# Landing waits for GpSimd's row scatters: inside a routing group, and between expert blocks

## The chip, the core and the metric

The kernel runs on one core of a Trainium2 chip. The metric is the device time of one execution in microseconds; before the change three runs gave 460.52, 463.66 and 467.50 us. One execution was profiled, and all rows below come from it. The core has TensorE (PE in the rows, PEld its weight loads), VectorE (DVE), ScalarE (ACT), GpSimd (POOL) and SyncE (SP, which here only starts DMAs). A "q" behind an engine's name is its sequencer, the part that reads the program, handles waits and passes work on.

## The reference

A graph attention layer over 128 graphs of 64 nodes, then a mixture of eight expert networks over the 8192 tokens, of which each token uses two:

```python
def _L0_gnn_ref(h, adj, W, a):
    Wh = jnp.matmul(h, W)
    e = e_src + jnp.swapaxes(e_dst, 1, 2)          # Wh @ a[:D], Wh @ a[D:]
    e = jnp.where(e > 0, e, ALPHA * e)
    alpha_w = jax.nn.softmax(jnp.where(mask, e, -jnp.inf), axis=-1)
    return jax.nn.elu(jnp.matmul(alpha_w, Wh))

def _L0_ffn_ref(x, Wg, bg, W1, b1, W2, b2):
    gate_scores = jnp.einsum('bsd,ed->bse', x, Wg) + bg
    topk_scores, topk_idx = jax.lax.top_k(gate_scores, K)      # K = 2 of E = 8
    topk_probs = jax.nn.softmax(topk_scores, axis=-1)
    ...
    for e in range(E):
        h = jax.nn.relu(jnp.einsum('bsd,hd->bsh', x, W1[e]) + b1[e])
        y = jnp.einsum('bsh,dh->bsd', h, W2[e]) + b2[e]
        out = out + combine[..., e:e + 1] * y

x = x + _L0_gnn_ref(_layernorm(x), adj, W, a)
x = x + _L0_ffn_ref(_layernorm(x), Wg, bg, W1, b1, W2, b2)
```

All sizes of a row are 128 (D), the hidden size of an expert is 512 (H).

## The kernel before

Each engine has its own program, written by hand; semaphores order the engines among each other. The work has three stages.

**Routing stage.** The 8192 tokens are cut into 16 groups of 512 (128 partitions with SUB = 4 tokens each). The groups run through a software pipeline of five steps: attention on TensorE, ScalarE and VectorE, the second norm, the gate, the choice of two experts, and at last the slot numbers. VectorE computes for every token and both of its experts a slot, a row number in the DRAM table `expert_slots`. A row there has 130 numbers: the 128 of the normed token, its weight (`WEIGHT`) and an id that says where the result belongs (`ID`). The row is put together in `rows0` or `rows1` (by turns, group by group): SyncE's `pass_on` copies the 128 numbers (L432, `rows<-xn` in the rows), VectorE writes the weight (L998, `first_weight`) and the id. GpSimd then scatters the group with eight indirect DMAs (L504), called dispatches here: k = 0 and 1 for the two experts, j = 0 to 3 for the four tokens of a partition, 128 rows of 520 bytes each. Every dispatch adds 16 to `rows_out0` or `rows_out1` when its rows have landed. Three others wait on that: `pass_on` before it refills the buffer, `first_weight` and `write_slots` (L868) on VectorE, each for the landing of the group two before.

**Expert stage.** The table is read back in blocks of 512 rows of one expert, block 0 on from when the first groups are in. A block is 24 matmuls of 512 columns and 8 transposes on TensorE (hi and lo halves of the weights and the activations), with ScalarE and VectorE between them. At a block's end VectorE multiplies the result by the tokens' weights into one of four buffers (`weigh`, L1122: `hrelu`, `hexp`, `u` and `xn` by turns, as ys[0] to ys[3]) and copies the ids (L1124, `ysi`). GpSimd's `send_rows` scatters the four rows of each partition into the DRAM table `moe_rows` with four more indirect DMAs (L521). `weigh` waits, before it reuses a buffer, for the landing of the sends from it, by `scattered0` to `scattered3`. There are 36 blocks here: 28 in a loop of seven turns over four buffers (`QUADS`), then pairs over the first two buffers and a rest of one or two. GpSimd sends block 0 only when all 16 groups are scattered.

**Tail.** SyncE reads `moe_rows` back, group by group, and VectorE, GpSimd and TensorE add it to x; ScalarE writes the output.

An instruction of GpSimd can wait for a semaphore, and its sequencer goes through the program in order; nothing behind a wait passes it.

Of the kernel before, what the change touches and what calls it, by code (L numbers as in the profile page):

```python
# [19 lines left out]
SUB = 4  # L20
# [12 lines left out]
BUFS = 4  # L33
QUADS = 7
# [41 lines left out]
def gnn_moe_kernel(nc, x, adj, w, wt, a, wg_t, bg, w1_t, b1_t, w2_t, b2_t, consts, out):  # L76
    ctx = ExitStack()
    with ctx:
# [3 lines left out]
        def sem(name):  # L82
            return ctx.enter_context(nc.semaphore(name))
# [116 lines left out]
        def moe_in(k, g):  # L200
            free = E if k == 0 else E - 1
            home = ((w1_raw, w2_raw), (w1_hi, w1_lo, w2_hi))[k][g // free][:, g % free]
            return home.bitcast(F32) if len(home.shape) == 2 else home.bitcast(F32).rearrange("p c d -> p (c d)")
# [130 lines left out]
        x_in, rows_out = ([sem(f"{n}{q}") for q in range(2)] for n in ("x_in", "rows_out"))  # L334
        scattered = [sem(f"scattered{b}") for b in range(BUFS)]
# [15 lines left out]
        def by_steps(eng, step, end=GROUPS + STAGES - 1):  # L351

            def at(t):
                step(t, [t - n if 0 <= t - n < GROUPS else None for n in range(STAGES)], t % 2, t // 2)

            for t in range(end):
                at(t)
# [5 lines left out]
        def pairs_and_rest(eng):  # L365

            eng.wait_ge(pairs_ok, 1)
            return [eng.value_load(until_i[0:1, E + n:E + n + 1], min_val=1, max_val=most) for n, most in ((0, 2 * E), (1, 2))]
# [15 lines left out]
        def sure_row(i):  # L384

            return i // 2 * CAP + i % 2 * GROUP
# [92 lines left out]
        @block.gpsimd  # L479
        def _(pool):  # L480
            nc.gpsimd.memset(adj_i[:, :], 0).then_inc(int_zeros, 1)
            nc.gpsimd.memset(pad_rows[:, :, :, :], 0.0).then_inc(row_zeros, 1)
            pool.wait_ge(c_cst, 16)
            pool.wait_ge(row_zeros, 1)
            nc.gpsimd.tensor_copy(pad_rows[:, 0, :, ID].bitcast(I32), cst[:, C_PAD:C_FULL]).then_inc(pads_ok, 1)
            nc.gpsimd.tensor_scalar(pad_rows[:, 1, :, ID].bitcast(I32), cst[:, C_PAD:C_FULL], float(GROUP), None, ALU.add).then_inc(pads_ok, 1)
            pool.wait_ge(pads_ok, 2)
            for q in range(2):
                pool.wait_ge(x_in[q], 16 * (GROUPS // 2))
            for i in range(SURE_BLOCKS):  # L490
                nc.gpsimd.dma_start(slots[sure_row(i):sure_row(i) + GROUP, :].rearrange("(p s) r -> p s r", s=SUB),
                                    pad_rows[:, i // 2 % 2, :, :]).then_inc(sure_out, 16)
            pool.wait_ge(sure_out, 16 * SURE_BLOCKS)

            def step(t, groups, q, m):
                gr = groups[4]
                if gr is not None:

                    pool.wait_ge(slot_ok, gr + 1)
                    pool.wait_ge(rowx_ok, 32 * (gr + 1))  # L500
                    pool.sem_inc(stood, 1)
                    for k in range(2):
                        for j in range(SUB):
                            nc.gpsimd.indirect_dma_start(  # L504
                                out=slots, out_offset=bass.IndirectOffsetOnAxis(
                                    ap=slot_i[q][:, k * SUB + j:k * SUB + j + 1], axis=0),
                                in_=rows[q][:, k, j, :], in_offset=None).then_inc(rows_out[q], 16)

            by_steps(pool, step)
            pairs, rest = pairs_and_rest(pool)  # L510

            def send_rows(i, b, landings=()):

                pool.wait_ge(ys_ok, i + (FIRST + 2))
                pool.sem_inc(stood, 1)
                for t in range(SUB):
                    if t == SUB // 2 and landings:
                        for of, sent in landings:
                            pool.wait_ge(scattered[of], sent * (16 * SUB))
                        pool.sem_inc(landed, 1)  # L520
                    nc.gpsimd.indirect_dma_start(  # L521
                        out=moe_rows, out_offset=bass.IndirectOffsetOnAxis(ap=ysi[b][:, t:t + 1], axis=0),
                        in_=ys[b][:, t, :], in_offset=None).then_inc(scattered[b], 16)

            def pool_sum(g):

                pool.wait_ge(moe_got[g], 16)
                x2 = x_all[:, g, :, :].rearrange("p s d -> p (s d)")
                nc.gpsimd.tensor_tensor(x2, x2, moe_in(0, g), ALU.add).then_inc(pool_sum_ok, 1)

            with pool.Fori(0, QUADS) as m:
                for b in range(BUFS):
                    send_rows(BUFS * m + b, b)
            for b in range(BUFS - 1):
                pool.wait_ge(scattered[b], QUADS * (16 * SUB))
            pool.sem_inc(landed, BUFS * QUADS - 1)
            with pool.Fori(0, pairs) as n:

                send_rows(2 * n + BUFS * QUADS, 0, ((3, QUADS), (1, n + QUADS)))
                send_rows(2 * n + (BUFS * QUADS + 1), 1, ((0, n + (QUADS + 1)),))  # L540
            with pool.Fori(0, rest) as r:
                send_rows(2 * pairs + r + BUFS * QUADS, 2, ((1, pairs + QUADS), (2, r + QUADS)))
            send_rows(2 * pairs + rest + BUFS * QUADS, 3)
            pool.wait_ge(scattered[2], (rest + QUADS) * (16 * SUB))
            pool.sem_inc(landed, 1)
            pool_sum(GROUPS - POOL_SUMS)
            pool.wait_ge(scattered[3], (QUADS + 1) * (16 * SUB))
            pool.sem_inc(landed, 1)
            for g in range(GROUPS - POOL_SUMS + 1, GROUPS):
                pool_sum(g)  # L550
# [984 lines left out]
```

## Time and profile before

| what | value |
|---|---|
| runs before, median (lowest to highest) | 463.66 us (460.52 to 467.50) |
| the profiled execution, its own time | 458.44 us |
| its span in the trace | 456.6 us |
| busy: TensorE, VectorE, ScalarE, GpSimd | 410.3, 359.4, 319.9, 285.9 us |
| mean granted TensorE clock | 0.968 of 2.4 GHz |
| DMA moved | 63.03 MB |

The span runs from the first to the last instruction; the execution's own time has 1.8 us more. The profiled execution lies 5.2 us below the median of the runs. Shares of busy time are means over stages with different limits, so the stages are read apart below: the routing stage ends near 215 us, the expert stage runs from about 176 to 430 us, and the tail follows. Times in rows are microseconds from the span's start, unless a column says nanoseconds.

### The profile page before, as it was taken

What the parts mean: (1) busy time and instruction counts of PE and PEld (TensorE: products, weight loads), DVE (VectorE), ACT (ScalarE), POOL (GpSimd) and SP (SyncE); (2) the same over time, 40 slices, a digit from 0 to 9 for tenths busy, and PEclk for the clock granted to TensorE, in tenths of its full rate; (3) what the DMA queues carried; (4) which work ended last, traced back from release to release, by engine and by line L of the source; (5) the groups of instructions that cost most, each with busy time, mean ns of one, the idle gap of its engine ahead of it and who ended that gap; (6) DMA issues with size and microseconds to landing.
All of it is one profiled execution on the core that took longest, in us unless ns stands there. A gap on an engine that the chain in (4) does not pass through costs nothing.

```text
span 456.6 us, 9056 instructions
## 1 busy us (share of the span) xinstructions
PE 410.3 (90%) x2231; PEld 309.2 (68%) x2246; DVE 359.4 (79%) x1410; ACT 319.9 (70%) x760; POOL 285.9 (63%) x292
## 2 busy tenths in 40 slices
PE   7889898889998887898989999999999999999950
PEld 3656666666666666686767877877887878888520
DVE  6479998999998898797778777796877768777924
ACT  2568888788888987577877676677767767877300
POOL 1030577777777777766377777776665656666670
PEclk9889999999999998799999999999999999999995
DMA  5589333333433344443423333342323233277699
GB/s 142 166 295 381 97 99 101 101 99 112 121 114 101 98 119 123 123 140 93 135 71 94 98 110 106 98 116 89 87 90 100 76 104 91 77 266 257 219 327 283
DMA packets 56291, 63.03 MB, mean 138 GB/s; under 512 B 7744, under 2 KB 40896, under 8 KB 56000
## 3 DMA queue, kind: packets, MB, share of 16 engines
q1 hardware_dynamic: 35728, 33.28, 24.7%
q0 software_dynamic: 9344, 20.10, 13.1%
q10 hardware_dynamic: 11184, 9.26, 6.7%
q8 instruction: 12, 0.20, 0.2%
q14 instruction: 23, 0.19, 0.2%
HBM read 27.28 MB, written 26.94 MB: 119 GB/s over the span
## 4 chain that ended last, share of the span: by engine, by line
PE 48%; DMA 20%; POOL 10%; DVE 7%; issue 7%; ACT 3%; SPq 3%; POOLq 0%; ACTq 0%; DVEq 0%
DMA rows<-xn 10%; POOL expert_slots L504 9%; PE bank L1433 7%; PE bank L1417 7%; PE bank L1430 7%; PE bank L1431 7%; DMA expert_slots<-rows,slot_i 7%; PE bank L1421 6%; PE bank L1418 6%; PE bank L1401 3%; PE bank L1409 3%; SPq L432 2%; DVE hl L1138 2%; POOL moe_rows L521 1%; DMA w_hi<-moe_rows 1%
## 5 line engine op out<-in xcount | busy, mean ns | idle before, releaser
L504 POOL DMA_INDIRECT expert_slots<-rows,slot_i x128 | 125.8, 983 | 54.7 <-issue 37.0
L696 ACT ACTIVATE yb<-bank,b_sb 128x512 f32<-128x512 f32 x36 | 24.8, 688 | 52.5 <-PE bank L1433 52.5
L1430 PE MATMUL bank<-hh,w_hi 128*128 128x512 f32 x144 | 60.9, 423 | 0.0
L1417 PE MATMUL bank<-xh,w_hi 128*128 128x512 f32 x144 | 58.9, 409 | 2.3 <-DVE w_lo L1100 1.5
L521 POOL DMA_INDIRECT moe_rows<-hrelu,ysi x40 | 41.8, 1045 | 27.1 <-issue 20.9
L1433 PE MATMUL bank<-hl,w_hi 128*128 128x512 f32 x144 | 58.2, 404 | 0.2
L1431 PE MATMUL bank<-hh,w_lo 128*128 128x512 f32 x144 | 57.7, 401 | 0.0
L1421 PE MATMUL bank<-xl,w_hi 128*128 128x512 f32 x144 | 57.2, 397 | 0.4 <-DVE xl L1107 0.4
L1418 PE MATMUL bank<-xh,w_lo 128*128 128x512 f32 x144 | 57.1, 397 | 0.0
L1131 DVE CAST hh<-z 128x512 fp32r<-128x512 f32 x36 | 17.0, 472 | 44.8 <-ACT z L686 44.5
L521 POOL DMA_INDIRECT moe_rows<-hexp,ysi x40 | 40.2, 1004 | 17.5 <-issue 10.1
L690 ACT ACTIVATE hh<-bank,b_sb 128x512 fp32r<-128x512 f32 x72 | 50.1, 697 | 0.0
L521 POOL DMA_INDIRECT moe_rows<-u,ysi x32 | 33.3, 1042 | 17.1 <-issue 8.2
L521 POOL DMA_INDIRECT moe_rows<-xn,ysi x32 | 33.5, 1047 | 12.8 <-issue 8.5
L1299 PE MATMUL bank<-mask_b,ident_b 128*128 128x512 bf16 x146 | 36.4, 378 | 0.7
L1417 PEld LDWEIGHTS bank<-xh,w_hi 128*128 128x128 f32 x144 | 27.4, 190 | 12.9 <-issue 6.4
L1433 PEld LDWEIGHTS bank<-hl,w_hi 128*128 128x128 f32 x144 | 27.3, 189 | 11.4 <-DVE hl L1138 4.8
L686 ACT ACTIVATE z<-bank,b_sb 128x512 f32<-128x512 f32 x36 | 24.8, 690 | 11.2 <-PE bank L1421 10.6
L1421 PEld LDWEIGHTS bank<-xl,w_hi 128*128 128x128 f32 x144 | 27.2, 189 | 7.2 <-DVE xl L1107 0.8
L1430 PEld LDWEIGHTS bank<-hh,w_hi 128*128 128x128 f32 x144 | 27.5, 191 | 5.7 <-DVE hh L1131 1.5
L1418 PEld LDWEIGHTS bank<-xh,w_lo 128*128 128x128 f32 x144 | 27.2, 189 | 5.8
L1431 PEld LDWEIGHTS bank<-hh,w_lo 128*128 128x128 f32 x144 | 27.5, 191 | 4.2
(166 smaller groups left out, 1048.2 us busy)
## 6 DMA issues: line engine op xcount, KB each, us to landing
rows<-xn SPq DMA_DIRECT2D x32, 256.0 KB, 3.3
xs<-expert_slots SPq DMA_DIRECT2D x27, 260.0 KB, 2.7
x_all<-x SPq DMA_DIRECT2D x16, 256.0 KB, 2.8
w_raw<-w_t SPq DMA_DIRECT2D x2, 2048.0 KB, 12.0
w_raw<-moe_rows SPq DMA_DIRECT2D x16, 256.0 KB, 4.3
out<-x_all ACTq DMA_DIRECT2D x16, 256.0 KB, 5.5
xs<-expert_slots ACTq DMA_DIRECT2D x11, 260.0 KB, 3.1
w_hi<-moe_rows SPq DMA_DIRECT2D x9, 256.0 KB, 4.1
```

The source lines that it names most:

```text
L504: nc.gpsimd.indirect_dma_start(out=slots, out_offset=bass.IndirectOffsetOnAxis(ap=slot_i[q][:, k * SUB + j:k * SUB + j + 1], axis=0), in_= ...
L521: nc.gpsimd.indirect_dma_start(out=moe_rows, out_offset=bass.IndirectOffsetOnAxis(ap=ysi[b][:, t:t + 1], axis=0), in_=ys[b][:, t, :], in_o ...
L686: nc.scalar.activation(hr[c], ps_h[c][:, :], ACT.Relu, bias=b1_sb[:, e, c:c + 1]).then_inc(r_ok, 1)
L690: nc.scalar.activation(hh[:, c, :], ps_h[c][:, :], ACT.Relu, bias=b1_sb[:, e, c:c + 1]).then_inc(hh_odd_ok, 1)
L696: nc.scalar.activation(yb[:, :], ps_y[:, :], ACT.Identity, bias=b2_sb[:, e:e + 1]).then_inc(yb_ok, 1)
L1299: nc.tensor.matmul(tiles(tile), ident_b[:, :], mask_b[:, :, :], start=True, stop=True)
L1417: nc.tensor.matmul(ps_h[c][:, :], w1_hi[:, e, chunk], xh[:, :], start=True, stop=False)
L1418: nc.tensor.matmul(ps_h[c][:, :], w1_lo[:, e, chunk], xh[:, :], start=False, stop=False)
L1421: nc.tensor.matmul(ps_h[c][:, :], w1_hi[:, e, chunk], xl[:, :], start=False, stop=True).then_inc(h_ps, 1)
L1430: nc.tensor.matmul(ps_y[:, :], w2_hi[:, e, c, :], hh[:, c, :], start=c == 0, stop=False)
L1431: nc.tensor.matmul(ps_y[:, :], w2_lo[:, e, c, :], hh[:, c, :], start=False, stop=False)
L1433: last = nc.tensor.matmul(ps_y[:, :], w2_hi[:, e, c, :], hl[:, c, :], start=False, stop=c == HC - 1)
```

## The change

GpSimd's program gets two kinds of waits; no other engine's program changes. In the routing stage the dispatches of k = 1 wait until the four of k = 0 of the same group have landed. In the expert stage a block's four sends wait until the four of the block before have landed; to that end the first turn of the loop of seven is written out, since block 0 has none before it. The pairs and the rest at the end stay as they are.

```diff
                     pool.sem_inc(stood, 1)
                     for k in range(2):
+                        if k > 0:
+                            pool.wait_ge(rows_out[q], 16 * SUB * (2 * (gr // 2) + 1))
                         for j in range(SUB):
                             nc.gpsimd.indirect_dma_start(
...
-            def send_rows(i, b, landings=()):
-
+            def send_rows(i, b, landings=(), before=None):
+
+                if before is not None:
+                    pool.wait_ge(scattered[(b - 1) % BUFS], before * (16 * SUB))
                 pool.wait_ge(ys_ok, i + (FIRST + 2))
...
-            with pool.Fori(0, QUADS) as m:
+            for b in range(BUFS):
+                send_rows(b, b, before=1 if b else None)
+            with pool.Fori(1, QUADS) as m:
                 for b in range(BUFS):
-                    send_rows(BUFS * m + b, b)
+                    send_rows(BUFS * m + b, b, before=m + 1 if b else m)
```

GpSimd's instructions for the first groups of the routing stage, before:

```order
L504 DMA expert_slots<-rows0,slot_i0 70656x130 [waits rowx_ok,sure_out,slot_ok]
L504 DMA expert_slots<-rows0,slot_i0 70656x130 x7
L504 DMA expert_slots<-rows1,slot_i1 70656x130 [waits slot_ok,rowx_ok]
L504 DMA expert_slots<-rows1,slot_i1 70656x130 x7
L504 DMA expert_slots<-rows0,slot_i0 70656x130 [waits slot_ok,rowx_ok]
```

The same groups on GpSimd now (`slot_ok` and `rowx_ok` say that a group's slots and copied rows are there):

```order
L506 DMA expert_slots<-rows0,slot_i0 70656x130 [waits rowx_ok,sure_out,slot_ok]
L506 DMA expert_slots<-rows0,slot_i0 70656x130 x3
L506 DMA expert_slots<-rows0,slot_i0 70656x130 [waits rows_out0]
L506 DMA expert_slots<-rows0,slot_i0 70656x130 x3
L506 DMA expert_slots<-rows1,slot_i1 70656x130 [waits slot_ok,rowx_ok]
L506 DMA expert_slots<-rows1,slot_i1 70656x130 x3
L506 DMA expert_slots<-rows1,slot_i1 70656x130 [waits rows_out1]
L506 DMA expert_slots<-rows1,slot_i1 70656x130 x3
```

Eight dispatches that stood in one run are now four, a wait for the landing of these four, and four more; between groups nothing is added.

GpSimd's loop over the expert blocks, before (one turn sends four blocks; `ys_ok` says that a block's rows are weighed):

```order
L531 ISA
L521 DMA moe_rows<-hrelu,ysi0 17408x128 [waits ys_ok]
L521 DMA moe_rows<-hrelu,ysi0 17408x128 x3
L514 REGISTER_ALU
L521 DMA moe_rows<-hexp,ysi1 17408x128 [waits ys_ok]
L521 DMA moe_rows<-hexp,ysi1 17408x128 x3
L514 REGISTER_ALU
L521 DMA moe_rows<-u,ysi2 17408x128 [waits ys_ok]
```

The same loop on GpSimd now, from its second turn on:

```order
L537 ISA
L518 ISA [waits scattered3]
L525 DMA moe_rows<-hrelu,ysi0 17408x128 [waits ys_ok]
L525 DMA moe_rows<-hrelu,ysi0 17408x128 x3
L517 ISA
L518 REGISTER_ALU [waits scattered0]
L525 DMA moe_rows<-hexp,ysi1 17408x128 [waits ys_ok]
L525 DMA moe_rows<-hexp,ysi1 17408x128 x3
L518 REGISTER_ALU [waits scattered1]
```

Ahead of each block's first send now stands a wait for the landing of the block before, and the sequencer works out the next block's number only behind it.

## Rows read from the trace of the kernel before

**Rows 1.** The page's costliest groups: busy us, mean ns, idle us before, releaser.

```profile
L504 POOL DMA_INDIRECT expert_slots<-rows,slot_i x128 | 125.8, 983 | 54.7 <-issue 37.0
```

**Rows 2.** Timeline of GpSimd: start, duration, instruction, idle before.

```profile
49.28 1.04 POOL L504 DMA_INDIRECT expert_slots<-rows,slot_i  x1 [14.67 <-DMA rows<-xn]
50.62 0.99 POOL L504 DMA_INDIRECT expert_slots<-rows,slot_i  x1 [0.30 <-issue]
...
69.94 0.96 POOL L504 DMA_INDIRECT expert_slots<-rows,slot_i  x1 [0.31 <-issue]
...
214.16 0.96 POOL L504 DMA_INDIRECT expert_slots<-rows,slot_i  x1 [0.30 <-issue]
223.49 1.07 POOL L521 DMA_INDIRECT moe_rows<-hrelu,ysi  x1 [8.37 <-issue]
...
388.69 0.96 POOL L521 DMA_INDIRECT moe_rows<-hrelu,ysi  x1 [1.24 <-DVE ysi L1124]
...
394.21 0.96 POOL L521 DMA_INDIRECT moe_rows<-hrelu,ysi  x1 [0.30 <-issue]
```

**Rows 3.** Chain that ended last, routing stage: start, us, what.

```profile
61.49 3.10 DMA rows<-xn
...
99.69 2.30 DMA expert_slots<-rows,slot_i
...
171.04 2.38 DMA expert_slots<-rows,slot_i
```

**Rows 4.** Timeline of VectorE, the weights' line L998.

```profile
102.08 0.18 DVE L998 RECIPROCAL rows<-gap 128x4 f32<-128x4 f32 x1
...
173.45 0.18 DVE L998 RECIPROCAL rows<-gap 128x4 f32<-128x4 f32 x1 [1.13 <-DMA expert_slots<-rows,slot_i]
...
185.08 0.18 DVE L998 RECIPROCAL rows<-gap 128x4 f32<-128x4 f32 x1 [0.64 <-DMA expert_slots<-rows,slot_i]
```

**Rows 5.** Fourth dispatches of groups 1 and 15, start to landing.

```profile
DMA to landing us min/median/max: 2.5/2.5/2.5
...
DMA to landing us min/median/max: 3.6/3.6/3.6
```

**Rows 6.** Timeline of GpSimd, pairs at the end of the expert stage.

```profile
399.37 1.00 POOL L521 DMA_INDIRECT moe_rows<-hexp,ysi  x1 [0.30 <-issue]
...
404.29 0.96 POOL L521 DMA_INDIRECT moe_rows<-hrelu,ysi  x1 [0.46 <-issue]
...
412.00 1.43 POOL L521 DMA_INDIRECT moe_rows<-hexp,ysi  x1 [0.30 <-issue]
...
417.50 0.96 POOL L521 DMA_INDIRECT moe_rows<-hrelu,ysi  x1 [0.62 <-issue]
```

**Rows 7.** The dispatches at 399.37 and 412.00, start to landing.

```profile
DMA to landing us min/median/max: 4.1/4.1/4.1
...
DMA to landing us min/median/max: 4.7/4.7/4.7
```

**Rows 8.** GpSimd's groups, 223 to 388.6 us, two of four; columns as in rows 1.

```profile
L521 POOL DMA_INDIRECT moe_rows<-xn,ysi x28 | 29.7, 1059 | 11.5 <-issue 7.3 <-DVE ysi L1124 4.2
...
L521 POOL DMA_INDIRECT moe_rows<-hexp,ysi x28 | 27.8, 992 | 12.0 <-issue 7.6 <-DVE ysi L1124 4.4
```

**Rows 9.** Sends into moe_rows, 300 to 386 us, start to landing.

```profile
DMA to landing us min/median/max: 2.2/2.4/3.6
```

**Rows 10.** Timeline of VectorE, weigh of blocks 4 and 30.

```profile
230.04 0.69 DVE L1122 TENSOR_TENSOR hrelu<-bank,meta 128x512 f32<-128x512 f32 x1 [4.05 <-DMA moe_rows<-hrelu,ysi]
...
400.06 0.68 DVE L1122 TENSOR_TENSOR hrelu<-bank,meta 128x512 f32<-128x512 f32 x1
```

**Rows 11.** Stretches: us; PE, PEld, DVE, ACT, POOL busy; PEclk; DMA share; GB/s.

```profile
10.00:20.00 10.00, 7.83 (x36) 5.21 (x36) 7.01 (x38) 4.80 (x15) 0.00 (x0) 0.83 0.57 167
...
60.00:140.00 80.00, 71.23 (x511) 52.70 (x518) 74.70 (x471) 65.95 (x221) 61.06 (x63) 1.00 0.36 107
...
220.00:240.00 20.00, 18.32 (x86) 13.32 (x86) 14.37 (x36) 15.68 (x28) 12.86 (x13) 1.00 0.24 74
...
320.00:360.00 40.00, 40.00 (x196) 32.08 (x195) 31.20 (x64) 29.49 (x49) 25.03 (x26) 1.00 0.30 89
```

## The prediction

> **What bounds the kernel now.** I read the costliest groups first, then GpSimd's own timeline, and last the rows of those who wait for it. GpSimd is busy 63% of the span, which suggests room. The timeline says otherwise: the 128 routing dispatches are the engine's largest group [rows 1], and they run back to back. From 49.28 to 214.16 lie 127 intervals [rows 2], 1.30 us each on average: about 0.96 of work and the 0.30 that stands ahead of every dispatch. Eight of them make 10.3 us a group.
>
> VectorE's line L998 of a group waits for the landing of the group two before. In the chain the last dispatch of group 4 starts at 99.69 and lands 2.30 later, at 101.99 [rows 3]; L998 runs at 102.08 [rows 4]. For group 11 it is 171.04 + 2.38 = 173.42, and L998 runs at 173.45 after an idle 1.13; at 185.08, where it waits for group 12, it has been idle 0.64 us [rows 3, 4]. So VectorE follows the landings with next to no slack, and **GpSimd sets the pace of the routing stage** from about 70 us on. The copies by SyncE have slack: the one that starts at 61.49 lands at 64.59, and group 2, which it serves, is dispatched from 69.94 [rows 2, 3].
>
> In the expert stage **TensorE sets the pace**: it is busy 40.00 of 40 us at full clock [rows 11], and from weigh of block 4 (230.04) to that of block 30 (400.06) a block takes 170.0 / 26 = 6.54 us [rows 10]. GpSimd starts its sends late, at 223.49, since the routing dispatches stand ahead of them. VectorE then idles 4.05 us for the first landing [rows 10], and GpSimd is four blocks behind. It works that off: 28 blocks take it 388.69 - 223.49 = 165.2 us, or 5.9 a block [rows 2], under TensorE's 6.54.
>
> **Part one, the wait inside a group.** It adds no work for an engine. Between groups a wait costs nothing today, because the sequencer has met it before the engine has emptied its queue. The new wait is for what GpSimd itself has just started, so the engine is empty when it ends: the fifth dispatch starts at the landing of the fourth plus a restart. Its price is landing + restart - interval.
>
> Landing: eight fourth dispatches (of the odd groups; those of the even ones show no landing) take 2.5, 2.6, 3.0, 3.1, 3.4, 2.9, 3.4 and 3.6 us, of which the first and the last are shown [rows 5]; the mean is 3.06. Eighth dispatches land in 2.30 and 2.38 [rows 3]. The difference falls where SyncE's next copy runs beside the fourth. I take 3.06, since that copy stays where it is relative to the group.
>
> Restart: the trace has the same kind of wait in the pairs at the end, where the third send waits for the landing of the block before. 399.37 + 4.1 = 403.5 and the send at 404.29, 412.00 + 4.7 = 416.7 and the send at 417.50 [rows 6, 7]: 0.8 us.
>
> So the price is 3.06 + 0.8 - 1.30 = 2.5 us a group, with 2.3 + 0.8 - 1.3 = 1.8 and 3.6 + 1.0 - 1.3 = 3.3 as bounds. L998 at 185.08 waits for group 12, so 13 such waits lie ahead of it: **+32.5 us** (23 to 43). Behind it VectorE goes its own way to the table of blocks. GpSimd's last dispatch ends at 215.1 + 16 x 2.5 = 255.1, and its first send, carried along by 32.5, would start at 256.0, so it is not held a second time. TensorE, ScalarE and the block loads queue behind the same VectorE steps. Queued behind the waiting instruction itself are the group's other dispatches, all later groups and every send.
>
> The Trainium skill, "DMA: Bandwidth & Descriptors", section "Anatomy of one DMA — SWDGE (gpsimd) path", has a transfer from GpSimd cost 2.0 us fixed, mostly the receipt of the write, plus its bytes at 436 GB/s. By it an estimate for 128 rows of 520 bytes is 2.15 us, whatever else runs, and the two stages together would give some 47 us where I get 65. The rows of this trace differ, 2.3 to 3.6 us [rows 3, 5], and I go by them.
>
> **Part two, the wait between blocks.** Three intervals, then a landing and a restart: the sends' means run from 0.99 to 1.06 us, over the four buffers 1.03 [rows 8], with the 0.30 idle 1.33, so 3 x 1.33 = 4.0; the median landing is 2.4 [rows 9]; the restart 0.8. That is 7.2 us a block, with 3 x 1.26 + 2.2 + 0.8 = 6.8 and 4.0 + 2.7 + 1.0 = 7.7 as bounds. The wait is hidden only as long as TensorE's 6.54 cover it, and they do not: **the sends become the bound of the expert stage**. GpSimd starts four blocks behind, never catches up, and each weigh waits for the landing four blocks back. 28 x 7.2 = 201.6 against 165.2, **+36.4 us** (25 to 50).
>
> The pairs at the end have no new wait, but two buffers instead of four, so the lag is paid there. Block 30's weigh needs block 28's landing. Today it comes 400.06 - 388.69 = 11.4 us after the first send of block 28; that landing alone needs 394.21 + 2.3 - 388.69 = 7.8 [rows 2, 3, 10]. So 3.6 us come back. From there on the pairs run at TensorE's pace as before, and the tail is unchanged.
>
> **Sum**: 32.5 + 36.4 - 3.6 = 65.3, and 458.44 + 65.3 = 523.7 us against the profiled execution. Its own time lies 5.2 below the median of the runs, so I predict **529 us**. Written-out sends and the registers cost nothing here, as GpSimd waits anyway.
>
> **Rivals.**
> 1. *Short landings.* With fewer dispatches in flight they take 2.3 and 2.2 us and the restart no more than 0.8: 23 + 25 - 4 = 44, that is 458.44 + 44 + 5.2 = 508 us. For it: the eighth dispatches. Against it: the copies that stretch the fourth are still there.
> 2. *Dispatches speed up*, the case on the other side, not slower than before. If the 1.30 us interval were back-pressure from rows still in flight, a drained queue would be dispatched faster. To pay for a wait of 2.5 us, each of a group's eight intervals would have to fall by 0.31, to 0.99, and a block's likewise; from there on the time is at or under 464. Against it: after an idle of 14.67 us, with nothing of GpSimd's in flight, the first dispatch took 1.04 us and the second started 1.34 after it [rows 2], no faster than the rest.
> 3. *TensorE's clock.* TensorE was busy 71.23 of 80 us at a mean granted clock of 1.00 in the routing stage, and 7.83 of 10 at 0.83 near the start [rows 11]. A group of 12.8 instead of 10.3 us makes its share 89% x 10.3 / 12.8 = 72%, so the clock may fall towards the lower of its two levels, 1.2 GHz. A step's 9.2 us of matmuls stay below 12.8 down to a mean clock of 0.72, so a dip costs nothing; held at 1.2 GHz, a step would need 18.3 us, 5.5 more, and 13 steps 72 more: about 600 us. In the expert stage 6.54 of 7.2 us is 91%, and 18.32 of 20 went at 1.00 [rows 11]. The Trainium skill, "TensorE: Matmul & The Clock Gate", section "HAM oscillation — how this bites in real kernels", tells of a kernel whose matmuls wait for a DMA between bursts and start at the low clock each time. By that rule the case of 600 us would hold; the trace has only the start's dip to show for it. Against the whole price: a slowed TensorE is busier, not idler.
> 4. *The wait is met before it is reached*, so that nothing changes, 464 us. The count asked for holds exactly the four dispatches just issued beside those of earlier groups, so only a program other than the listed one could do that.
>
> **How the numbers follow.** The forecast has 0.76, rival 1 0.13, rival 2 0.03, rival 3 at a price over 25 us 0.05, rival 4 0.03. The bounds give 458.44 + 23 + 25 - 4 = 502 and 458.44 + 43 + 50 - 4 = 547, and with the 5.2 of the runs 508 to 553; I reach down to 502, as a run of after may lie by the profiled one and not the median. That takes in rival 1 and leaves out the others and a part of the forecast's own edges. 2% are 9.3 us, about what a measurement of this kernel can tell from no change. Slower by more than that holds the forecast and rivals 1 and 3, 0.94; rival 4 and half of rival 2 are the 0.045 within, the rest of rival 2 is faster.
>
> **What would show it.** In the timeline of GpSimd, idle of 2.5 to 3 us ahead of every fifth dispatch, and some 12.8 us from group to group; L998 with waits of about 2.5 us in every step; the first send near 256; every weigh from block 5 on waiting for a landing, 7.2 us apart; TensorE no longer busy throughout the expert stage. I would be wrong if the interval within four dispatches fell below 1.2, if the restart were far from 0.8, or if weigh waited for TensorE and not for landings.

## The result, and the profile after

With the waits the kernel takes 517.59 us (median of ten runs, 515.15 to 521.23) against 460.34 us (458.99 to 467.50): 1.1241 times as long, 95% interval 1.1193 to 1.1288. Here and below medians and ranges are of all runs, while the ratios and their intervals are formed from fast runs alone, those within 1.5% of the fastest of their kernel, so that a ratio is not always the quotient of the medians. The profiled execution of after took 518.0 us with a span of 516.2, that of before 458.44 and 456.6, so the two traces differ by 59.6 us.

The page of after, part 4 (the chain that ended last, shares by engine) and the first line of part 5, which answers to [rows 1]:

```profile
POOL 41%; issue 25%; DMA 19%; PE 7%; DVE 2%; SPq 2%; ACT 2%; POOLq 1%; DVEq 0%
...
L506 POOL DMA_INDIRECT expert_slots<-rows,slot_i x128 | 127.9, 1000 | 84.4 <-issue 36.1
```

Before, this chain had 48% PE and 10% POOL. Now it runs over GpSimd, the idle between its instructions ("issue") and its landings from the first dispatch, at 49.51 us, to the landing of block 28 near 460; from there it runs over TensorE, which works off the pairs, and through the tail. The dispatches themselves hardly changed (127.9 us of work against 125.8); the idle ahead of them grew by 29.7.

The timeline of GpSimd, after (answers to [rows 2]): the fourth and fifth dispatches of group 1 and of group 2, then the first send, the last send of block 2 and the first of block 3, and the first send of block 28:

```profile
65.05 1.50 POOL L506 DMA_INDIRECT expert_slots<-rows,slot_i  x1 [0.30 <-issue]
69.03 0.96 POOL L506 DMA_INDIRECT expert_slots<-rows,slot_i  x1 [2.48 <-DMA expert_slots<-rows,slot_i]
...
77.87 1.31 POOL L506 DMA_INDIRECT expert_slots<-rows,slot_i  x1 [0.30 <-issue]
80.77 0.99 POOL L506 DMA_INDIRECT expert_slots<-rows,slot_i  x1 [1.59 <-DMA expert_slots<-rows,slot_i]
...
248.19 1.22 POOL L525 DMA_INDIRECT moe_rows<-hrelu,ysi  x1 [0.70 <-issue]
...
267.60 0.96 POOL L525 DMA_INDIRECT moe_rows<-u,ysi  x1 [0.30 <-issue]
270.63 0.96 POOL L525 DMA_INDIRECT moe_rows<-xn,ysi  x1 [2.07 <-DMA moe_rows<-u,ysi]
...
453.83 0.96 POOL L525 DMA_INDIRECT moe_rows<-hrelu,ysi  x1 [0.31 <-issue]
```

The landings of the dispatches at 65.05 and at 267.60 in the same trace, from start to landing:

```profile
DMA to landing us min/median/max: 3.7/3.7/3.7
...
DMA to landing us min/median/max: 2.2/2.2/2.2
```

The two stages restart differently. 65.05 + 3.7 = 68.8, and the fifth dispatch starts at 69.03, 0.3 us later. 267.60 + 2.2 = 269.8, and the next block's first send starts at 270.63, 0.8 us later.

VectorE, after: two of the weights' rows (L1004, before L998 [rows 4]) and three of weigh (L1128, before L1122 [rows 10]):

```profile
113.19 0.18 DVE L1004 RECIPROCAL rows<-gap 128x4 f32<-128x4 f32 x1 [3.55 <-DMA expert_slots<-rows,slot_i]
...
209.79 0.18 DVE L1004 RECIPROCAL rows<-gap 128x4 f32<-128x4 f32 x1 [0.55 <-DMA expert_slots<-rows,slot_i]
...
255.31 0.69 DVE L1128 TENSOR_TENSOR hrelu<-bank,meta 128x512 f32<-128x512 f32 x1 [4.47 <-DMA moe_rows<-hrelu,ysi]
...
299.69 0.69 DVE L1128 TENSOR_TENSOR u<-bank,meta 128x512 f32<-128x512 f32 x1 [2.28 <-DMA moe_rows<-u,ysi]
...
460.14 0.69 DVE L1128 TENSOR_TENSOR hrelu<-bank,meta 128x512 f32<-128x512 f32 x1 [13.71 <-DMA moe_rows<-hrelu,ysi]
```

The row at 209.79 is the one that stood at 185.08 [rows 4]: 24.7 us later. Every weigh from block 4 to 30 now ends an idle time on a landing, and block 30, where the pairs have two buffers, waits 13.71 us: the lag is paid there.

Stretches of after, columns as in [rows 11]:

```profile
60.00:100.00 40.00, 32.84 (x214) 23.57 (x217) 29.08 (x188) 27.77 (x90) 26.38 (x27) 0.96 0.29 84
...
180.00:200.00 20.00, 14.59 (x83) 10.07 (x84) 13.35 (x85) 13.67 (x45) 14.10 (x14) 0.75 0.36 105
...
300.00:340.00 40.00, 37.39 (x172) 26.93 (x170) 28.42 (x60) 26.21 (x45) 23.99 (x22) 1.00 0.27 81
```

TensorE is no longer full in the expert stage (93%), and its clock dips in the routing stage without setting the pace there. It dips again where the lag is paid. There TensorE had been idle for 10.78 us, and the mean granted clock was 0.64 of 2.4 GHz over 450 to 460 us and 0.68 over 460 to 470. Its first row after that idle time, and two pieces of the chain that ended last, a slow and a later one:

```profile
461.22 1.09 PE L1415 MATMUL bank<-cst,yb 128*128 128x128 f32 x4 [10.78 <-DVE ysi L1130]
...
464.02 0.43 PE bank L1437
...
471.60 0.23 PE bank L1437
```

From 462.31 to 466.54 the chain takes 0.42 us from one matmul to the next, ten of them, and 0.23 us later on.

### The profile page after: what moved, and what is told of

It reads as the page before. It is cut to its first block, busy times and chain, and to the rows that moved or that the text cites. A ratio compares the mean times of both kernels' runs of the same rounds, so it can differ in the third digit from the quotient of the medians.

```text
span 516.2 us, 9062 instructions
## 1 busy us (share of the span) xinstructions
PE 438.5 (85%) x2231; PEld 313.5 (61%) x2246; DVE 359.1 (70%) x1410; ACT 322.8 (63%) x760; POOL 293.6 (57%) x292
## 4 chain that ended last, share of the span: by engine, by line
POOL 41%; issue 25%; DMA 19%; PE 7%; DVE 2%; SPq 2%; ACT 2%; POOLq 1%; DVEq 0%
POOL expert_slots L506 24%; POOL moe_rows L525 17%; DMA moe_rows<-u,ysi 4%; DMA moe_rows<-hrelu,ysi 4%; DMA moe_rows<-hexp,ysi 3%; DMA moe_rows<-xn,ysi 3%; DMA rows<-xn 3%; DMA w_hi<-moe_rows 1%; PE bank L1436 1%; PE bank L1437 1%; PE bank L1439 1%; DVE hrelu L1128 1%; SPq L466 1%; ACT prob L597 1%; PE bank L1324 1%
## 5 line engine op out<-in xcount | busy, mean ns | idle before, releaser
L506 POOL DMA_INDIRECT expert_slots<-rows,slot_i x128 | 127.9, 1000 | 84.4 <-issue 36.1
L1423 PE MATMUL bank<-xh,w_hi 128*128 128x512 f32 x144 | 60.7, 422 | 5.8 <-issue 3.6
L1436 PE MATMUL bank<-hh,w_hi 128*128 128x512 f32 x144 | 63.1, 438 | 2.5 <-DVE hh L1137 2.5
L1439 PE MATMUL bank<-hl,w_hi 128*128 128x512 f32 x144 | 61.6, 428 | 0.6
L525 POOL DMA_INDIRECT moe_rows<-hexp,ysi x40 | 43.3, 1083 | 26.7 <-DVE ysi L1130 13.8
L525 POOL DMA_INDIRECT moe_rows<-hrelu,ysi x40 | 44.3, 1109 | 24.7 <-DMA moe_rows<-xn,ysi 11.0
L1415 PE MATMUL bank<-cst,yb 128*128 128x128 f32 x144 | 22.4, 279 | 15.3 <-DVE ysi L1130 14.4
L637 ACT ACTIVATE xn<-x_all,shift,rstds 128x128 f32<-128x128 f32 x64 | 26.4, 483 | 7.5 <-DVE shift L989 7.5
```

The costliest lines, as they stand in the source:

```text
L506: nc.gpsimd.indirect_dma_start(out=slots, out_offset=bass.IndirectOffsetOnAxis(ap=slot_i[q][:, k * SUB + j:k * SUB + j + 1], axis=0), in_= ...
L525: nc.gpsimd.indirect_dma_start(out=moe_rows, out_offset=bass.IndirectOffsetOnAxis(ap=ysi[b][:, t:t + 1], axis=0), in_=ys[b][:, t, :], in_o ...
L637: nc.scalar.activation(xn2[q][:, j, :], x_all[:, bass.ds(gx, 1), j, :].rearrange("p g d -> p (g d)"), ACT.Identity, bias=shift[:, j:j + 1] ...
L1423: nc.tensor.matmul(ps_h[c][:, :], w1_hi[:, e, chunk], xh[:, :], start=True, stop=False)
L1436: nc.tensor.matmul(ps_y[:, :], w2_hi[:, e, c, :], hh[:, c, :], start=c == 0, stop=False)
L1439: last = nc.tensor.matmul(ps_y[:, :], w2_hi[:, e, c, :], hl[:, c, :], start=False, stop=c == HC - 1)
```

## The experiments

Each kernel is the kernel of before or of after with one thing changed; the traces named are those of its profiled execution. Runs of one batch share their runs of before (median 464.13 us in the first batch, 461.02 in the second), and ratios are against those. The first batch has the group wait alone, the block wait alone, the waits for landings that are over and the block wait at the send; the second has the other three.

**The group wait alone.** The kernel before with this:

```diff
+                        if k > 0:
+                            pool.wait_ge(rows_out[q], 16 * SUB * (2 * (gr // 2) + 1))
```

> Only the wait inside a routing group; the sends of the blocks as before. Theory (each stage is bound by GpSimd on its own, so the two prices add): the first send comes 24.7 us later, as with the whole change, the expert stage then runs as before, 460.3 + 24.7 = 485 us. Rival (the routing delay is taken in later, since TensorE has waits to give back): well under 15 us, below 475 us. In the trace the fifth dispatch of odd groups follows the landing of the fourth by 0.3 us.

Measured: 483.65 us (483.05 to 484.30), ratio 1.0434 (1.0342 to 1.0526). The timeline of its GpSimd, an even and then an odd group, fourth and fifth dispatch:

```profile
102.60 1.31 POOL L506 DMA_INDIRECT expert_slots<-rows,slot_i  x1 [0.30 <-issue]
105.66 0.95 POOL L506 DMA_INDIRECT expert_slots<-rows,slot_i  x1 [1.76 <-DMA expert_slots<-rows,slot_i]
...
114.49 0.96 POOL L506 DMA_INDIRECT expert_slots<-rows,slot_i  x1 [0.30 <-issue]
117.97 0.96 POOL L506 DMA_INDIRECT expert_slots<-rows,slot_i  x1 [2.52 <-DMA expert_slots<-rows,slot_i]
```

Its waits in sum (us in total, times, longest):

```profile
POOL expert_slots L506 <- DMA expert_slots<-rows,slot_i: 33.4, 16, 3.8
```

The fifth dispatch of the odd group follows the landing of the fourth as expected: 114.49 + 3.2 = 117.7, and it starts at 117.97. The first send comes at 249.65, 26.2 us later than before where 24.7 were expected, and the 28 blocks of the loop then take 165.6 us as before (165.2). The routing delay is not taken in later: the rival's 475 us is left behind. The share of the change that stands in the routing stage is there with the routing wait alone.

**The block wait alone.** The kernel after without those two lines.

> Only the wait between blocks; the routing stage as before. Theory: the 28 blocks of the loop take 205 us instead of 165.2, some 5 us come back at the pairs, so 460.3 + 40 - 5 = 495 us, and with the kernel above the two prices add up to the whole, 57 to 60 us. Rival (the block wait costs only because the routing wait brings GpSimd late into the expert stage; starting at 223.5 us as before it catches up): under 10 us, below 470 us.

Measured: 494.57 us (490.73 to 499.81), ratio 1.0646 (1.0532 to 1.0760). The block wait costs its price also when GpSimd comes to the expert stage on time, so the rival falls. The two prices add up to 10.8% (8.7 to 12.9 by the ends of their intervals); the whole change's 12.4% lies within. So the prices add, as those of two stages in a row with their own bound do, as far as these intervals can tell.

**The same waits for landings that are over.** The kernel after, with waits at the same places (but for group 0 and block 1, which have no landing so far back):

```diff
-                        if k > 0:
-                            pool.wait_ge(rows_out[q], 16 * SUB * (2 * (gr // 2) + 1))
+                        if k > 0 and gr > 0:
+                            pool.wait_ge(rows_out[1 - q], 16 * 2 * SUB * ((gr + 1) // 2))
...
-                    pool.wait_ge(scattered[(b - 1) % BUFS], before * (16 * SUB))
+                    pool.wait_ge(scattered[(b - 2) % BUFS], before * (16 * SUB))
...
-                send_rows(b, b, before=1 if b else None)
+                send_rows(b, b, before=1 if b > 1 else None)
...
-                    send_rows(BUFS * m + b, b, before=m + 1 if b else m)
+                    send_rows(BUFS * m + b, b, before=m + 1 if b > 1 else m)
```

> The same number of waits at the same places, but for landings that are over by then: the fifth dispatch waits for the landing of the group before, a block's sends for the landing of the block two before. Theory (the price is the flight time of what was just sent): no price, 460 us within 1%. Rival (a wait in the run of dispatches costs by itself, since it stops the sequencer and empties the queue, some 0.5 us for each of 15 groups and 26 blocks): about 480 us.

Measured: 462.55 us (458.72 to 466.05), ratio 1.0020 (0.9958 to 1.0082): no price that shows. The timeline of its GpSimd around a fifth dispatch, here group 5's fourth and fifth:

```profile
105.53 1.30 POOL L506 DMA_INDIRECT expert_slots<-rows,slot_i  x1 [0.31 <-issue]
107.14 1.01 POOL L506 DMA_INDIRECT expert_slots<-rows,slot_i  x1 [0.30 <-issue]
```

The fifth dispatch has the 0.30 us of idle that stand ahead of every dispatch: a wait in the run of dispatches is free when the sequencer, ahead of its engine, finds it met. The 28 blocks of the loop take 165.3 us here. So what costs is the flight time of what was just sent, and that the engine is empty when it ends.

**The block wait at the send itself.** The kernel after with this, and the loop of seven written out so that the wait is on a constant:

```diff
-                if before is not None:
-                    pool.wait_ge(scattered[(b - 1) % BUFS], before * (16 * SUB))
                 pool.wait_ge(ys_ok, i + (FIRST + 2))
                 pool.sem_inc(stood, 1)
+                if before is not None:
+                    pool.wait_ge(scattered[(b - 1) % BUFS], before * (16 * SUB))
...
-            for b in range(BUFS):
-                send_rows(b, b, before=1 if b else None)
-            with pool.Fori(1, QUADS) as m:
-                for b in range(BUFS):
-                    send_rows(BUFS * m + b, b, before=m + 1 if b else m)
+            for i in range(BUFS * QUADS):
+                b, m = i % BUFS, i // BUFS
+                send_rows(i, b, before=(m + 1 if b else m) if i else None)
```

> The whole change, with the block wait put last, directly on the block's first send, behind the wait for the weighed rows and behind the increment of a semaphore that nobody reads; for that the 28 blocks are written out. Theory (what stands between the wait and the send makes the restart 0.8 us in the expert stage, against 0.27 us in the routing stage): 27 x 0.53 = 14 us less than with the change, about 503 us, 6.8 us a block. Rival (a restart in the expert stage takes 0.8 us wherever the wait stands): 517 us as before, 7.3 us a block.

Measured: 504.48 us (503.44 to 507.27), ratio 1.0894 (1.0789 to 1.0998), 13 us under the change as it stands; in the traces the 28 blocks of the loop take 192.7 us, 12.9 less than with the change. The timeline of its GpSimd at two borders of blocks:

```profile
300.85 1.36 POOL L525 DMA_INDIRECT moe_rows<-xn,ysi  x1 [0.30 <-issue]
303.75 0.96 POOL L525 DMA_INDIRECT moe_rows<-hrelu,ysi  x1 [1.54 <-DMA moe_rows<-xn,ysi]
...
315.07 1.35 POOL L525 DMA_INDIRECT moe_rows<-hexp,ysi  x1 [0.30 <-issue]
317.96 0.96 POOL L525 DMA_INDIRECT moe_rows<-u,ysi  x1 [1.53 <-DMA moe_rows<-hexp,ysi]
```

The landing of the send at 300.85, from its start:

```profile
DMA to landing us min/median/max: 2.6/2.6/2.6
```

300.85 + 2.6 = 303.45, and the next block's first send starts at 303.75: the restart is 0.3 us here. The idle is 1.54 us, where the change has 2.07 to 2.17 from block 2 on. The writing-out alone does not do it: the first four blocks of after are written out too, with the wait ahead of the increment, and block 3's first send, at 270.63, still has an idle of 2.07.

**An increment behind the group wait.** The group wait alone, and one line more:

```diff
                             pool.wait_ge(rows_out[q], 16 * SUB * (2 * (gr // 2) + 1))
+                            pool.sem_inc(stood, 1)
```

> The group wait alone, with the increment of a semaphore that nobody reads put between the wait and the fifth dispatch. Theory (an instruction between a wait and the dispatch behind it adds some 0.5 us to the restart): the idle ahead of the fifth dispatch grows from 1.6 and 2.7 to 2.1 and 3.2 us, 13 x 0.53 = 7 us more than with the group wait alone, about 490 us. Rival (the restart is 0.3 us in the routing stage in any case): 483.7 us as with the group wait alone.

Measured: 490.32 us (488.07 to 491.90), ratio 1.0647 (1.0590 to 1.0705), against 483.65 and 1.0434 (1.0342 to 1.0526) without the line, in the other batch. From its timeline, and its waits in sum:

```profile
104.31 1.30 POOL L507 DMA_INDIRECT expert_slots<-rows,slot_i  x1 [0.30 <-issue]
107.87 0.96 POOL L507 DMA_INDIRECT expert_slots<-rows,slot_i  x1 [2.25 <-DMA expert_slots<-rows,slot_i]
```

```profile
POOL expert_slots L507 <- DMA expert_slots<-rows,slot_i: 39.7, 16, 3.7
```

Sixteen waits grew from 33.4 to 39.7 us. The dispatch at 104.31 lands after 2.8 us, at 107.1, and the next starts at 107.87: the restart is 0.8 us. The time grew by 6.7 us by the medians of two batches, and the first send comes 5.4 us later in the trace (255.01 against 249.65), where 7 was expected. An increment of a semaphore between a wait and the dispatch is what tells the two restarts apart, in either stage; no other instruction was tried there.

**The copy held back.** The group wait alone, and SyncE's copy for a group, which runs while GpSimd dispatches the group before it, waits for the first four landings of that group too (the count is a number worked out from m and q, positive from m = 1 on):

```diff
-                xn2_due, sent, passed = [v if isinstance(v, int) else nc.snap(v) for v in
-                                         (SUB * g + SUB, 16 * 2 * SUB * m, 32 * g)]
+                xn2_due, sent, passed, half = [v if isinstance(v, int) else nc.snap(v) for v in
+                                               (SUB * g + SUB, 16 * 2 * SUB * m, 32 * g,
+                                                16 * SUB * (2 * m - 1 + 2 * q))]
...
                     sp.wait_ge(rows_out[q], sent)
+                    sp.wait_ge(rows_out[1 - q], half)
```

> The group wait alone, and the copy of the next rows by SyncE held back until a group's first four dispatches have landed, so that it no longer runs beside them. Theory (the copy stretches the landing of the fourth dispatch from 2.3 to over 3 us): the idle ahead of the fifth dispatch falls to 1.3 to 1.6 us in all groups, the price from 2.06 to 1.3 us a group, about 10 us less, 474 us. Rival (the landing is stretched by the dispatches in flight themselves, or the copy, held back, now comes late): no change or slower, 484 us or more.

Measured: 480.81 us (478.55 to 483.33), ratio 1.0458 (1.0405 to 1.0511); by the medians 2.8 us under the group wait alone, but that ran in the other batch, and by the ratios (1.0458 and 1.0434) nothing is gained: the times don't tell the two apart. The trace tells more: the first send comes at 244.07, 5.6 us earlier than with the group wait alone. An even and an odd group, and the waits in sum:

```profile
100.86 1.30 POOL L508 DMA_INDIRECT expert_slots<-rows,slot_i  x1 [0.30 <-issue]
103.74 1.03 POOL L508 DMA_INDIRECT expert_slots<-rows,slot_i  x1 [1.57 <-DMA expert_slots<-rows,slot_i]
...
112.93 0.96 POOL L508 DMA_INDIRECT expert_slots<-rows,slot_i  x1 [0.30 <-issue]
115.49 1.32 POOL L508 DMA_INDIRECT expert_slots<-rows,slot_i  x1 [1.61 <-DMA expert_slots<-rows,slot_i]
```

```profile
POOL expert_slots L508 <- DMA expert_slots<-rows,slot_i: 27.0, 16, 2.3
```

The odd groups' idle fell to that of the even ones, and the sum of waits from 33.4 to 27.0 us: the copy does stretch the landing, which the rival denied. But only the odd groups had it to give back, so the sum fell by 6.4 us over the stage and not by the 10 that I expected from all.

**The sends early.** The kernel before, with GpSimd's wait for the table moved behind the loop:

```diff
             by_steps(pool, step)
-            pairs, rest = pairs_and_rest(pool)
...
             pool.sem_inc(landed, BUFS * QUADS - 1)
+            pairs, rest = pairs_and_rest(pool)
             with pool.Fori(0, pairs) as n:
```

> The kernel before, but GpSimd reads the table's two numbers, for which it waits, behind the loop of seven and not ahead of it, so that the first sends can go as soon as the routing dispatches are out. Theory (GpSimd's lag at the start of the expert stage costs VectorE 4.05 us ahead of block 4 and 1.3 us at the two next): first send at 215.5 instead of 223.5 us, no wait of VectorE for landings, 4 to 5 us less, a ratio of 0.99. Rival (TensorE takes up the wait later, or GpSimd's earlier sends collide with the last loads): no change.

Measured: 457.86 us (455.21 to 461.48), ratio 0.9954 (0.9914 to 0.9994). It is the only kernel here that comes out ahead of the one before, by half of what I expected, and so little that the interval barely leaves 1 out. The last routing dispatch and the first send, and weigh of block 4:

```profile
216.07 0.96 POOL L504 DMA_INDIRECT expert_slots<-rows,slot_i  x1 [0.30 <-issue]
217.33 0.96 POOL L520 DMA_INDIRECT moe_rows<-hrelu,ysi  x1 [0.30 <-issue]
```

```profile
228.61 0.68 DVE L1122 TENSOR_TENSOR hrelu<-bank,meta 128x512 f32<-128x512 f32 x1
```

The sends follow the dispatches at once and VectorE's 4.05 us [rows 10] are gone. A part had been given back before as well: weigh of block 5 came at 235.50, 5.46 us after that of block 4 at 230.04, where a block takes 6.54. The trace gives the sum. From weigh of block 3 to that of block 4 it takes 7.56 us instead of 11.52, 3.96 less, and from there to that of block 30 171.42 instead of 170.02, 1.4 more, so 2.6 us are gained. The two spans, 456.6 us both, don't show it, since in this execution the routing stage ended later and weigh of block 0 came at 200.26 instead of 197.66. The first send came at 217.33 and not at 215.5, since the dispatches themselves ended 1.9 us later in this execution.

## Why the prediction was right, and where its size was off

The forecast was 529 us in a range of 502 to 553; measured were 517.59. The sum was 65.3 us, and the trace shows 59.6.

- *GpSimd sets the pace of the routing stage.* Right. VectorE waited for landings at L1004 from group 2 to group 14; L1004 of group 14 is 24.7 us late, and so is the first send: 248.19 against 223.49. Forecast were 32.5.
- *The price inside a group: landing + restart - interval.* The form is right, **the restart is the term that was mis-sized**. I took 0.8 us from the pairs at the end [rows 6, 7]. There an increment stands between the wait and the send; in the routing stage the wait is on the dispatch itself, and the restart is 0.3 us. From the fourth to the fifth dispatch pass 3.27 us on average over the 16 groups, before 1.37, so a group pays 1.90, and 13 x 1.90 = 24.7. Of the 7.8 us by which I was over, 0.53 x 13 = 6.9 are the restart. The increment put behind the wait brought the higher price back, 5.4 us of it by the first send. One of the prediction's own signs of being wrong, a restart far from 0.8, thus came true in the routing stage and not in the expert stage.
- *The landing of 3.06.* Its mean held (3.27 - 0.27 = 3.0), but by luck. I had only the odd groups, whose eight fourth dispatches now land in 3.36 us on average. Those of the even groups show no landing; from the fourth to the fifth dispatch they take 2.92 us, so with the restart of 0.27 I estimate that they land in some 2.65 (the kernel with the block wait at the send has the same waits in the groups and shows these landings: 2.6 on average). The two errors cancel. That the copy stretches the landing was right for the odd groups alone.
- *The sends become the bound of the expert stage.* Right. From the first send to that of block 28 pass 453.83 - 248.19 = 205.6 us, 7.34 a block; forecast were 201.6 and 7.2. From a block's last send to the next block's first it took 3.19 us on average (forecast 2.4 + 0.8); the first three intervals took 4.22 instead of 4.0. I had counted 28 waits, but block 28 is a pair's and has none (it follows block 27's last send after 1.27 us); that and the longer intervals work against each other.
- *The lag is paid at the pairs.* Right in place, 13.71 us of VectorE's idle at block 30. From the first send of block 28 to this weigh pass 6.3 us against 11.4, so 5.1 came back and not 3.6. The 7.8 us that I took from before for the way from block 28's first send to its landing have in them a stall of 2.03 us ahead of its second send; after, that send comes 1.26 behind the first.
- *TensorE's clock.* In the routing stage the mean granted clock was 0.96 of 2.4 GHz over 60 to 180 us and 0.74 over 180 to 220, means over its two levels, and it cost nothing that shows: fifth dispatches and weighs end on landings. Dips near the end of that stage are not new: the trace of before has 0.83 over 180 to 200 (the prediction names only the dip near the start), and the kernel whose waits cost nothing has 0.75 over 180 to 200. A TensorE held at its lower level would have been the case of 600 us. The Trainium skill's page "TensorE: Matmul & The Clock Gate", section "HAM oscillation — how this bites in real kernels", tells of a kernel whose matmuls wait between bursts and start each at the low clock. Here the waits between bursts brought only these dips in the routing stage, and in the expert stage none (1.00 over 260 to 440 us). Where the lag is paid the low clock did come, behind 10.78 us of idle, and there it stands on the chain that ended last: ten matmuls take 4.2 us where ten take 2.3 later on, so that I estimate its cost at some 2 us. The prediction had the pairs at TensorE's pace "as before" and this at nothing.
- *Dispatches that speed up.* No. Behind a drained queue they still start 1.26 to 1.27 us apart (270.63 and its followers have 0.30 of idle each).
- *The runs.* I had added 5.2 us for the distance of the profiled execution to the median of three runs; the median of ten lies 1.9 above it. That is 3.3 of the 11.4 us between 529 and 517.6.

Sum of the steps as measured: 24.7 + 40.4 - 5.1 = 60.0, against the 59.6 that the spans differ by.

## What to carry to other kernels

An engine's busy share does not say whether a wait on it is free: look in its timeline for a stretch without idle beyond what stands ahead of every instruction, and for rows elsewhere that start when its work lands. Where nothing else hides it, as in both stages here, a wait for the landing of what an engine itself has just sent costs the flight time and the restart, less one interval; a wait for the landing before that cost nothing here. If such a wait must be there, put it on the very instruction that needs it (13 us here), and put other waits, like the one for the table, behind the work that doesn't need them (2 to 3 us here).

## What the runs showed of the hardware that I had not expected

An increment of a semaphore between a wait and a dispatch on GpSimd makes the restart 0.8 us instead of 0.3: put in, in the routing stage, and moved away, in the expert stage. The copy stretches the fourth dispatch's landing in odd groups (idle of 2.48 us and more in six of eight in after, in five of eight with the group wait alone) and hardly in even ones (1.58 to 1.73 in seven of eight), though it starts about 1.1 us behind the group's first dispatch in both: groups 1 and 2 start at 61.25 and 74.08, the copies beside them at 62.32 and 75.17. Why is open; odd and even groups differ in their buffers, and no run here separates these.
